# Embedding tower with three cross layers: a ninth split pair per chunk, fewer low parts on VectorE, layer 2 of chunk 0 around the second layer 0

## The chip, the cores and the metric

The kernel runs on one core of a Trainium2 chip. The metric is the device time of one execution in microseconds (us), as the median of several executions. A profile of one execution gives the times of single instructions. TensorE is PE in the rows (its weight loads are PEld), VectorE is DVE, ScalarE is ACT, GpSimd is POOL, SyncE is SP.

## What is computed

For each of 512 samples, 32 embedding rows of 16 numbers are gathered, one from each of 32 tables. Three cross layers follow, and then a small tower:

```
x0 = h = e                                   # 512 x 32 x 16
for i in range(3):
    z = (x0[:, :, None, :] * h[:, None, :, :]).reshape(B, F * G, E)
    y = relu(einsum('oc,bce->boe', W[i], z) + b[i][None, :, None])       # 128 outputs
    keep, h = (y[:, :64], y[:, 64:]) if i != 2 else (y, y)
    xs.append(keep)
z = sum(concatenate(xs, axis=1), axis=2)     # 512 x 256
h = maximum(concatenate([z, dense], axis=1) @ W_top1 + b_top1, 0)        # 512
h = maximum(h @ W_top2 + b_top2, 0)                                      # 256
y = h @ W_top3                                                           # 1
```

All of it is float32.

## The kernel before

The batch is cut into 16 chunks of 32 samples, so that a chunk has 32 x 16 = 512 columns. A layer of a chunk is cut into steps. A step (layer, chunk, k) is one product on VectorE of 128 partitions x 2048 (four tiles of 512 columns), written into one of five slots of z, and then two pairs of tiles on TensorE that add into one bank of PSUM. Layer 0 has one step, for its products are symmetric (the squares come apart, as zl_full, zl_high and zl_parts). Layers 1 and 2 have four steps each, k = 0 to 3. A layer's end is a ReLU on ScalarE: twice into the two halves of h1 or of h2 (h_even, h_odd by the chunk's parity), from which the next layer's products are made, and once into kept01 or kept2, which VectorE sums over the 16 components (L464).

A pair is multiplied in one of two ways. An unsplit pair (L646) is two float32 matmuls of 512 columns; the profile shows each as two MATMUL rows, so a pair is x4. A split pair (L659) is six matmuls of the type fp32r: ScalarE writes the high part of the products (z_high, L533), VectorE (L454) or GpSimd (L393) writes the low part (z_low, products minus high part), and TensorE adds high by high, high by low weights, and low by high. z_high and z_low have four slots. The table SPLIT names the pairs of layers 1 and 2 that are split, and both pairs of layer 0 are split too; chunk 0 has no split pair. BY_VECTOR names the pairs whose low part VectorE makes; the others are GpSimd's.

What stands on each engine is written out by hand. FIRST is the order of the steps after the first layer 0, and TURN is the order of nine steps that comes back for each chunk c: three steps of layer 1 of c, layer 0 of c + 1, the last step of layer 1 of c, the last two steps of layer 2 of c - 1, and the first two of layer 2 of c. `behind` puts a split pair on TensorE two steps behind its products, `lows` puts VectorE's low part one step behind them, and `outputs` says at which step ScalarE makes a layer's ReLUs. Each engine works through its list in order.

The data come in this way. GpSimd gathers rows from the tables (L380, eight gathers a chunk), SyncE stores them to x_scratch in DRAM, and loads them back spread over the partitions: x_pair (eight loads of 512 KB a chunk, from which layers 1 and 2 are made) and x_rep and x_rot (1.25 MB, for layer 0). Chunk 0 takes a short way: TensorE spreads the gathered rows with a matrix of ones and zeros (spread_first, L676), ScalarE copies one bank of the result to x_rep (L592), and VectorE makes the products from x_rep and the other banks (L474). ScalarE itself starts four of the eight x_pair loads of chunk 0, ahead of that copy. keep_warm (L680) puts small transposes without a use on TensorE, BUSY of them ahead of spread_first and WARM of them ahead of the first step of layer 1 and of layer 2 of chunk 0. Behind the last chunk come the three matrix products of the tower (L716 to L741), in split form for the first two.

## Time and profile before

| | |
|---|---|
| median of 3 executions | 553.5 us (552.7 to 554.1) |
| the profiled execution | 552.57 us, of which the span of the profile is 550.5 us |
| mean granted clock of TensorE in the profile | 0.978 |
| busy share of the span: PE, DVE, ACT, POOL | 90%, 80%, 43%, 50% |
| moved by DMA | 94.77 MB, 172 GB/s over the span |

Busy is the time in which an engine works on an instruction, without its waits. An engine at 90% can still be one that waits for another in each turn, so the rows of one turn say more than the shares.

### The profile page before, as it was taken

To read this page: it belongs to the slowest core of one execution; us is meant where nothing else is said; L and a number is where in the kernel's file an instruction comes from. 1 tells how busy PE (TensorE), PEld (TensorE's weight loads), DVE (VectorE), ACT (ScalarE), POOL (GpSimd) and SP (SyncE) were. 2 spreads that over 40 slices of the span, in tenths; PEclk is the share of its full clock that TensorE was granted. 3 is DMA by queue.
4 is the path that set the end of the run, shared out by engine and by line. 5 is a ranking of instruction groups with operands and counts; after the bars stand their busy time and mean duration, and the time that the engine had idled before them with its cause. 6 is when DMAs were issued, how large, how long until landed. Compare 5 with 4: busy or idle time off the path is not lost.

```text
span 550.5 us, 4609 instructions
## 1 busy us (share of the span) xinstructions
PE 496.9 (90%) x1552; PEld 287.3 (52%) x1552; DVE 441.6 (80%) x281; ACT 235.4 (43%) x300; POOL 276.6 (50%) x191
## 2 busy tenths in 40 slices
PE   0706997999999999999999999999999999999997
PEld 0503453555555555555555565555555555555455
DVE  1005679699898989898989898998989897979573
ACT  1004334354535445445455544545455455453332
POOL 5760219357484847483847567483848431414000
PEclk9957999999999999999999999999999999999999
DMA  7681997977979796979898998969696979470200
GB/s 245 125 217 48 237 239 150 241 173 193 208 179 207 179 209 173 215 193 195 189 201 177 215 176 210 206 182 209 179 207 178 207 178 217 88 154 0 84 1 0
DMA packets 58223, 94.77 MB, mean 172 GB/s; under 512 B 7844, under 2 KB 15012, under 8 KB 57944
## 3 DMA queue, kind: packets, MB, share of 16 engines
q1 hardware_dynamic: 50856, 90.82, 72.7%
q10 hardware_dynamic: 3248, 2.60, 2.0%
q0 software_dynamic: 4096, 1.06, 1.5%
q8 instruction: 12, 0.20, 0.2%
q14 instruction: 11, 0.09, 0.1%
HBM read 92.29 MB, written 2.10 MB: 171 GB/s over the span
## 4 chain that ended last, share of the span: by engine, by line
PE 36%; DVE 35%; issue 12%; ACT 6%; another core or an unknown queue 5%; DMA 4%; SPq 1%; ACTq 1%; DVEq 0%
DVE z L447 22%; PE acc L646 15%; PE acc L659 12%; DVE z_low L454 4%; DVE z L435 4%; PE x_bank L646 3%; DVE sum L464 3%; DVE zl_parts L459 2%; ACT z_high L533 2%; DMA x_pair<-x_scratch 2%; DMA dense_rows<-in_dense 2%; ACT h L554 2%; ACT kept L554 2%; PE acc L686 1%
## 5 line engine op out<-in xcount | busy, mean ns | idle before, releaser
L646 PE MATMUL acc<-z,w_direct 128*128 128x512 f32 x492 | 228.9, 600 | 15.2 <-DVE z L447 15.0
L393 POOL TENSOR_TENSOR z_low<-z,z_high 128x1024 fp32r<-128x1024 f32 x59 | 140.4, 2380 | 198.5 <-ACT z_high L533 198.2
L533 ACT ACTIVATE z_high<-z 128x1024 fp32r<-128x1024 f32 x120 | 125.2, 1056 | 174.5 <-DVE z L447 139.4
L380 POOL DMA_INDIRECT gathered<-in_table,row x128 | 135.9, 1062 | 35.3 <-issue 28.0
L646 PEld LDWEIGHTS acc<-z,w_direct 128*128 128x128 f32 x492 | 91.9, 191 | 115.2 <-issue 87.8
L447 DVE TENSOR_TENSOR z<-h,x_pair 128x2048 f32<-128x2048 f32 (+1 forms) x65 | 144.5, 2248 | 6.2 <-ACT h L554 6.2
L454 DVE TENSOR_TENSOR z_low<-z,z_high 128x1024 fp32r<-128x1024 f32 x61 | 79.8, 1308 | 26.5 <-ACT z_high L533 26.5
L659 PE MATMUL acc<-z_high,w_high 128*128 128x512 f32 x198 | 89.4, 532 | 0.0
L447 DVE TENSOR_TENSOR z<-h_odd,x_pair 128x2048 f32<-128x2048 f32 x32 | 71.8, 2282 | 12.2 <-ACT h_odd L554 12.2
L447 DVE TENSOR_TENSOR z<-h_even,x_pair 128x2048 f32<-128x2048 f32 (+1 forms) x33 | 71.9, 2217 | 10.1 <-ACT h_even L554 5.1
L646 PE MATMUL x_bank<-z,w_direct 128*128 128x512 f32 x172 | 79.1, 592 | 0.4 <-issue 0.4
L659 PE MATMUL acc<-z_high,w_low 128*128 128x512 f32 x198 | 61.9, 394 | 0.0
L659 PE MATMUL acc<-z_low,w_high 128*128 128x512 f32 x198 | 61.3, 390 | 0.0
L659 PEld LDWEIGHTS acc<-z_high,w_high 128*128 128x128 f32 x198 | 37.5, 189 | 35.5 <-issue 33.0
L646 PEld LDWEIGHTS x_bank<-z,w_direct 128*128 128x128 f32 x172 | 32.5, 189 | 31.8 <-issue 29.9
L554 ACT ACTIVATE h<-acc,columns 64x512 f32<-64x512 f32 x32 | 20.8, 652 | 50.5 <-PE acc L659 46.6
L659 PEld LDWEIGHTS acc<-z_low,w_high 128*128 128x128 f32 x198 | 37.2, 188 | 8.7
L659 PEld LDWEIGHTS acc<-z_high,w_low 128*128 128x128 f32 x198 | 37.1, 188 | 8.4
L435 DVE TENSOR_TENSOR z<-spare,x_rot 128x2048 f32<-128x2048 f32 x15 | 34.3, 2284 | 0.0
L554 ACT ACTIVATE kept<-acc,columns 64x512 f32<-64x512 f32 (+1 forms) x40 | 27.2, 681 | 6.7 <-PE acc L659 5.9
L686 PE MATMUL acc<-z 128*128 128x512 f32 x8 | 5.7, 877 | 20.5 <-DVE z L474 20.5
L464 DVE TENSOR_REDUCE sum<-kept 128x32 f32<-128x512 f32 x32 | 21.7, 677 | 2.0 <-ACT kept L554 2.0
(139 smaller groups left out, 244.0 us busy)
## 6 DMA issues: line engine op xcount, KB each, us to landing
x_pair<-x_scratch SPq DMA_DIRECT2D x124, 512.0 KB, 9.6
x_rot<-x_scratch SPq DMA_DIRECT2D x60, 256.0 KB
x_rep<-x_scratch SPq DMA_DIRECT2D x15, 256.0 KB
w_direct<-in_W SPq DMA_DIRECT2D x2, 1024.0 KB, 10.1
gathered<-in_table,row POOLq DMA_INDIRECT x128
x_scratch<-gathered SPq DMA_DIRECT2D x32, 64.0 KB
x_pair<-x_scratch ACTq DMA_DIRECT2D x4, 512.0 KB
x_pair<-in_W_top SPq DMA_DIRECT2D x2, 512.0 KB
```

Of the source, the lines that this page charges most:

```text
L380: pool.indirect_dma_start(gathered[:, c % X_SLOTS, j, :], None, table, bass.IndirectOffsetOnAxis(ap=rows.bitcast(U32), axis=0),).then_inc( ...
L393: nc.gpsimd.tensor_tensor(z_low[:, slot_of(pair)], products_of(pair), z_high[:, slot_of(pair)].bitcast(F32), ALU.subtract).then_inc(low_po ...
L435: nc.vector.tensor_tensor(z[:, step.group % Z_SLOTS], spare[:].unsqueeze(1).to_broadcast([P, GROUP, N]), x_rot[:], ALU.mult).then_inc(z_ma ...
L447: nc.vector.tensor_tensor(z[:, step.group % Z_SLOTS, first:end], h[:].unsqueeze(1).to_broadcast([P, end - first, N]), x_pair[:, chunk % 2, ...
L454: nc.vector.tensor_tensor(z_low[:, slot_of(pair)], products_of(pair), z_high[:, slot_of(pair)].bitcast(F32), ALU.subtract).then_inc(low_dv ...
L459: nc.vector.scalar_tensor_tensor(out=zl_parts[:], in0=zl_high[:].bitcast(F32), scalar=signs[:, 0:1], in1=zl_full[:], op0=ALU.mult, op1=ALU ...
L464: nc.vector.tensor_reduce(total[:, chunk * ROWS:(chunk + 1) * ROWS], kept.rearrange("p (b e) -> p b e", b=ROWS), AX.X, ALU.add).then_inc(m ...
L533: nc.scalar.activation(z_high[:, slot_of(pair)], products_of(pair), ACT.Copy).then_inc(high_made, 1)
L554: return nc.scalar.activation(dst, bank[rows, :], ACT.Relu, bias=bias[rows, layer:layer + 1])
L646: op = nc.tensor.matmul(bank_of(pair)[:], w_direct[:, first + i], products_of(pair)[:, i], start=i == 0 and pair is OPENS[pair.layer, pair ...
L659: op = nc.tensor.matmul(bank_of(pair)[:], w[:, at + i], zs[:, slot, i], start=part == i == 0 and pair is OPENS[pair.layer, pair.chunk], st ...
L686: op = nc.tensor.matmul(acc[0][:], w_sym[:, 2 * pair.i + i], products_of(pair)[:, i], start=pair.i == i == 0, stop=False)
```

## The change

Four things are changed together.

1. SPLIT has a seventh pair, (2, 3, 1), so nine pairs of a chunk are split instead of eight. BY_VECTOR loses (2, 1, 1), so VectorE makes three low parts a chunk instead of four, and GpSimd six instead of four. In the last chunk no pair of step (2, 15, 0) is split, and the last three pairs are VectorE's.
2. In FIRST, layer 2 of chunk 0 stands whole, two steps ahead of layer 0 of chunk 1 and two behind it; before, layer 0 of chunk 1 came first, and the last two steps of that layer 2 came within the next turn. `outputs` moves ScalarE's ReLUs of layer 0 one step later in each turn, and `behind` puts the layer 0 pairs of chunk 2 one step behind their products, as those of chunk 1.
3. At the start, ScalarE starts one of its four x_pair loads ahead of the copy to x_rep, and the other three behind the squares. The matrix sel is loaded as 32 rows instead of 128, last instead of first of ScalarE's first loads, into zeros that VectorE writes (128 x 1536 instead of 128 x 512). BUSY goes from 30 to 26, WARM from 22 to 25. Some small tensors (idx, dense_rows, wl_high) share the memory of larger ones, which makes room for the new weights.
4. In the tower, the second product runs m outside and k inside, so that its first bank is ready half way, and the last steps (the ReLU on VectorE, the third product and the copy of the result) run in two halves of 256 columns, in two banks.

```diff
-BUSY, WARM = 30, 22
+BUSY, WARM = 26, 25
-FIRST = [(1, 0, k) for k in range(GROUPS)] + [(0, 1, 0), (2, 0, 0), (2, 0, 1)]
+FIRST = [(1, 0, k) for k in range(GROUPS)] + [(2, 0, 0), (2, 0, 1), (0, 1, 0), (2, 0, 2), (2, 0, 3)]
-SPLIT = ((1, 0, 1), (1, 1, 1), (1, 2, 1), (2, 0, 1), (2, 1, 1), (2, 2, 1))
+SPLIT = ((1, 0, 1), (1, 1, 1), (1, 2, 1), (2, 0, 1), (2, 1, 1), (2, 2, 1), (2, 3, 1))
-BY_VECTOR = ((0, 0, 1), (1, 1, 1), (2, 0, 1), (2, 1, 1))
+BY_VECTOR = ((0, 0, 1), (1, 1, 1), (2, 0, 1))
...
-        if not chunk or of not in AT:
+        if not chunk or of not in AT or (layer, chunk, k) == (2, CHUNKS - 1, 0):
             return "tensor"
...
-    at = {(0, c): PLACE[2, c - 1, 0] if c >= 2 else PLACE[1, c, 0] for c in range(CHUNKS)}
-    at |= {(1, c): PLACE[2, c - 1, GROUPS - 1] if c else PLACE[2, 0, 0] for c in range(CHUNKS)}
+    at = {(0, c): PLACE[2, c - 1, 1] if c >= 2 else PLACE[1, c, 0] for c in range(CHUNKS)}
+    at |= {(1, c): PLACE[2, c - 1, GROUPS - 1] if c >= 2 else PLACE[2, c, 0] for c in range(CHUNKS)}
...
+    at[2, 0] = PLACE[1, 1, 1]
...
-            due[min(n + (1 if (pair.layer, pair.chunk) == (0, 1) else 2), len(PLAN) - 1)].append(pair)
+            due[min(n + (1 if pair.layer == 0 and pair.chunk <= 2 else 2), len(PLAN) - 1)].append(pair)
...
-            nc.vector.memset(x_first, 0.0).then_inc(first_zeroed, 1)
+            nc.vector.memset(x_rot[:, 0:3, :], 0.0).then_inc(first_zeroed, 1)
...
             act.wait_ge(x_stored[0], 32)
-            for k in range(GROUPS):
-                load_half(act, 0, k, 1)
+            load_half(act, 0, 0, 1)
             act.wait_ge(small_here, 16 * SMALL)
             act.wait_ge(spread, 1)
             nc.scalar.activation(x_rep[:], rep_bank[:], ACT.Copy).then_inc(first_copied, 1)
             squares(0)
+            for k in range(1, GROUPS):
+                load_half(act, 0, k, 1)
...
-            for k in range(4):
-                pe.wait_ge(hid1_rounded, k + 1)
-                for m in range(2):
...
+            for m in range(2):
+                for k in range(4):
...
+            for half, cols in enumerate(HALVES):
+                pe.wait_ge(hid2_dve, half + 1)
+                nc.tensor.matmul(out_bank[half][0:1, cols], wt3[:, 1:2], hid2[:, 1, cols], start=False,
+                                 stop=True).then_inc(top3_done, 1)
```

Three places show how the instructions move. Line numbers are those of each kernel, so L541 of the changed kernel is L533 of the one before.

The first place is ScalarE at the start, from the rounding of the dense rows to the first ReLU of layer 0 (h). Before:

```order
L586 ACTIVATE dense_high<-spare 51x512
L300 DMA x_pair<-x_scratch 64x4x512 x4
L592 ACTIVATE x_rep<-x_bank 128x512
L548 ACTIVATE zl_full<-x_rep 128x512
L550 ACTIVATE zl_high<-zl_full 128x512
L597 ACTIVATE w_high<-w_direct 128x256 x6
L554 ACTIVATE h<-acc,columns 64x512 x2
```

And in the changed kernel:

```order
L594 ACTIVATE dense_high<-spare 51x512
L305 DMA x_pair<-x_scratch 64x4x512
L599 ACTIVATE x_rep<-x_bank 128x512
L556 ACTIVATE zl_full<-x_rep 128x512
L558 ACTIVATE zl_high<-zl_full 128x512
L305 DMA x_pair<-x_scratch 64x4x512 x3
L606 ACTIVATE w_high<-w_direct 128x256 x7
L562 ACTIVATE h<-acc,columns 64x512 x2
```

Three of the four loads have moved from ahead of the copy to x_rep to behind the squares.

The second place is VectorE, from the products of layer 1 of chunk 0 (z<-h) to those of layer 1 of chunk 1 (z<-h again). z<-h_even is layer 2 of chunk 0, and z<-spare,x_rot is layer 0 of chunk 1. Before:

```order
L447 TENSOR_TENSOR z<-h,x_pair 128x2048 x3
L435 TENSOR_TENSOR z<-spare,x_rot 128x2048
L459 SCALAR_TENSOR_TENSOR zl_parts<-zl_high,signs,zl_full 128x512
L447 TENSOR_TENSOR z<-h_even,x_pair 128x1024 x2
L454 TENSOR_TENSOR z_low<-z,z_high 128x1024
L447 TENSOR_TENSOR z<-h_even,x_pair 128x2048
L464 TENSOR_REDUCE sum<-kept 128x32
L447 TENSOR_TENSOR z<-h,x_pair 128x2048 x3
```

And in the changed kernel:

```order
L452 TENSOR_TENSOR z<-h,x_pair 128x2048 x3
L452 TENSOR_TENSOR z<-h_even,x_pair 128x1024 x2
L452 TENSOR_TENSOR z<-h_even,x_pair 128x2048
L469 TENSOR_REDUCE sum<-kept 128x32
L440 TENSOR_TENSOR z<-spare,x_rot 128x2048
L464 SCALAR_TENSOR_TENSOR zl_parts<-zl_high,signs,zl_full 128x512
L452 TENSOR_TENSOR z<-h_even,x_pair 128x2048
L459 TENSOR_TENSOR z_low<-z,z_high 128x1024
L452 TENSOR_TENSOR z<-h_even,x_pair 128x2048
L452 TENSOR_TENSOR z<-h,x_pair 128x2048 x3
```

Two steps of layer 2 now stand ahead of layer 0 of chunk 1, and two more behind it, ahead of layer 1 of chunk 1.

The third place is ScalarE in a turn in the middle of the program, from the squares (zl_high) to the copy that serves the next layer 0 (spare). h_odd or h_even is the ReLU of layer 1, h that of layer 0, z_high a high part. Before:

```order
L550 ACTIVATE zl_high<-zl_full 128x512
L533 ACTIVATE z_high<-z 128x1024 x3
L554 ACTIVATE h_odd<-acc,columns 64x512 x2
L554 ACTIVATE kept<-acc,columns 64x512
L554 ACTIVATE h<-acc,columns 64x512 x2
L554 ACTIVATE kept<-acc,columns 64x512
L533 ACTIVATE z_high<-z 128x1024 x4
L554 ACTIVATE kept<-x_bank,columns 128x512
L541 ACTIVATE spare<-x_rep 128x512
```

And in the changed kernel:

```order
L558 ACTIVATE zl_high<-zl_full 128x512
L541 ACTIVATE z_high<-z 128x1024 x3
L562 ACTIVATE h_even<-acc,columns 64x512 x2
L562 ACTIVATE kept<-acc,columns 64x512
L541 ACTIVATE z_high<-z 128x1024 x2
L562 ACTIVATE h<-acc,columns 64x512 x2
L562 ACTIVATE kept<-acc,columns 64x512
L541 ACTIVATE z_high<-z 128x1024 x3
L562 ACTIVATE kept<-acc,columns 128x512
L549 ACTIVATE spare<-x_rep 128x512
```

Two high parts, of the new pair (2, 3, 1) and of (2, 0, 1), now stand ahead of the ReLU into h; before, (2, 0, 1) stood behind it.

## Rows read from the trace of the kernel before

**Rows 1.** The page: busy us, share of the span and instructions of each engine.

```profile
PE 496.9 (90%) x1552; PEld 287.3 (52%) x1552; DVE 441.6 (80%) x281; ACT 235.4 (43%) x300; POOL 276.6 (50%) x191
```

**Rows 2.** Busy us by engine in one turn: stretch, length, engines, granted clock, DMA share, GB/s.

```profile
287.80:317.13 29.33, 28.73 (x91) 16.71 (x89) 26.89 (x17) 14.50 (x18) 18.24 (x12) 1.00 0.89 195
```

**Rows 3.** Timeline, VectorE's first products of the first and last such turn: start, length.

```profile
111.82 2.28 DVE L447 TENSOR_TENSOR z<-h,x_pair 128x2048 f32<-128x2048 f32 x1
...
493.13 2.28 DVE L447 TENSOR_TENSOR z<-h,x_pair 128x2048 f32<-128x2048 f32 x1
```

**Rows 4.** Timeline of that one turn: in brackets the idle time before, and what ended it.

```profile
302.56 3.70 PE L646 MATMUL acc<-z,w_direct 128*128 128x512 f32 x8 [0.60 <-DVE z L447]
...
312.39 1.31 ACT L554 ACTIVATE h<-acc,columns 64x512 f32<-64x512 f32 x2 [2.68 <-PE acc L659]
...
314.32 1.99 ACT L533 ACTIVATE z_high<-z 128x1024 fp32r<-128x1024 f32 x2
...
315.39 1.23 DVE L454 TENSOR_TENSOR z_low<-z,z_high 128x1024 fp32r<-128x1024 f32 x1 [1.77 <-ACT z_high L533]
...
317.13 2.28 DVE L447 TENSOR_TENSOR z<-h,x_pair 128x2048 f32<-128x2048 f32 x1
```

**Rows 5.** The chain that ended last, in that turn: start, length, what.

```profile
306.26 1.38 PE acc L659 x6
307.64 1.72 PE acc L646 x4
```

**Rows 6.** Timeline, low parts and squares of VectorE beside low parts of GpSimd.

```profile
63.73 0.74 DVE L459 SCALAR_TENSOR_TENSOR zl_parts<-zl_high,signs,zl_full 128x512 fp32r<-128x512 f32 x1
...
88.86 2.41 POOL L393 TENSOR_TENSOR z_low<-z,z_high 128x1024 fp32r<-128x1024 f32 x1
88.89 2.93 DVE L459 SCALAR_TENSOR_TENSOR zl_parts<-zl_high,signs,zl_full 128x512 fp32r<-128x512 f32 x1
...
300.57 2.40 POOL L393 TENSOR_TENSOR z_low<-z,z_high 128x1024 fp32r<-128x1024 f32 x1
...
302.43 1.63 DVE L454 TENSOR_TENSOR z_low<-z,z_high 128x1024 fp32r<-128x1024 f32 x1
```

**Rows 7.** Timeline of the start.

```profile
19.42 2.93 ACTq L300 DMA_DIRECT2D x_pair<-x_scratch  x4
...
20.33 1.02 PE L676 MATMUL x_bank<-x_rot 128*128 128x512 f32 x2
...
43.82 0.60 ACT L592 ACTIVATE x_rep<-x_bank 128x512 f32<-128x512 f32 x1 [27.43 <-remote]
```

**Rows 8.** ScalarE's DMA queue from 22 to 26 us: packets, MB, share of 16 engines.

```profile
q10 hardware_dynamic: 271, 0.52, 66.6%
```

**Rows 9.** The same queue from 36 to 40 us.

```profile
q10 hardware_dynamic: 131, 0.24, 25.6%
```

**Rows 10.** Busy us in a stretch of the start, columns as in rows 2.

```profile
40.00:44.00 4.00, 0.00 (x0) 0.00 (x0) 0.00 (x0) 0.18 (x1) 0.00 (x0) 0.50 0.02 2
```

**Rows 11.** Timeline from layer 2 of chunk 0 to layer 1 of chunk 1.

```profile
69.47 2.36 DVE L447 TENSOR_TENSOR z<-h_even,x_pair 128x1024 f32<-128x1024 f32 x2 [4.99 <-issue]
...
70.84 3.67 PE L646 MATMUL x_bank<-z,w_direct 128*128 128x512 f32 x8 [0.43 <-issue]
...
75.08 0.68 DVE L464 TENSOR_REDUCE sum<-kept 128x32 f32<-128x512 f32 x1
...
78.96 6.69 DVE L447 TENSOR_TENSOR z<-h,x_pair 128x2048 f32<-128x2048 f32 x3 [3.21 <-ACT h L554]
```

**Rows 12.** Timeline of the end.

```profile
545.62 0.69 ACT L627 ACTIVATE x_pair<-acc,columns 128x512 f32<-128x512 f32 x1 [4.61 <-PE acc L734]
545.85 0.75 DVE L514 TENSOR_SCALAR x_pair<-acc,columns 128x512 f32<-128x512 f32 x1 [4.11 <-PE acc L734]
546.36 1.02 PE L739 MATMUL acc<-x_pair,columns 128*1 128x512 f32 x2 [0.55 <-ACT x_pair L627]
...
548.28 0.68 DVE L517 COPY x_pair<-acc 1x512 f32<-1x512 f32 x1 [1.68 <-PE acc L741]
```

More of the change, by code:

```diff
@@ L103, in plan @@
     order = FIRST + [(layer, c + offset, k) for c in range(1, CHUNKS + 1) for layer, offset, k in TURN
-                     if c + offset < CHUNKS]
+                     if c + offset < CHUNKS and (layer, c + offset, k) not in FIRST]
     return start, [step(*of) for of in order]
@@ L155 @@
             key=lambda pair: pair.split)
-LAST_SLOT = max((pair for step in PLAN for pair in step.by("vector", "pool") if pair.split % PAIR_SLOTS == 0),
-                key=lambda pair: pair.split)
-assert LAST_SLOT.chunk < CHUNKS - 1 and AT[SPLIT[1]] + 2 == 2 * N // P and SPLIT[1][0] == 1
+LAST_IN = sorted((pair for step in PLAN for pair in step.by("vector", "pool")), key=lambda pair: pair.split)[-PAIR_SLOTS:]
+SLOTS = [pair.split % PAIR_SLOTS for pair in LAST_IN]
+assert LAST_IN[0].chunk < CHUNKS - 1 and AT[SPLIT[1]] + 2 == 2 * N // P and SPLIT[1][0] == 1
 def flat(tiles):
@@ L219, in dlrm_tower @@
         wd_parts = sb("wd_parts", [COPIES * DENSE, N], F32R)
+        idx = x_pair[:, 1, 0, 0, 0:CHUNKS * GATHERS].bitcast(I32)
+        dense_rows = x_pair[:, 1, 0, 1, 0:BATCH // P * COPIES * DENSE].rearrange("p (t c e) -> p t c e", c=COPIES, e=DENSE)
+        wl_high = zl_high[:, 0:P]
         w0 = z[:, 2].rearrange("p t n -> p (t n)")[:, 0:(2 * GROUP + 1) * P].rearrange("p (t o) -> p t o", o=P)
@@ L236, in dlrm_tower @@
         wd = free[0:COPIES * DENSE, 10, :]
-        wt1_high, wt1_low = z_high[:, 0], z_low[:, 0]
+        wt1_high, wt1_low = z_high[:, SLOTS[0]], z_low[:, SLOTS[0]]
         wt2_high, wt2_low = [flat(w[:, 0:2 * N // P]) for w in (w_high, w_low)]
         sum01_high, sum01_low = zl_high[:], zl_parts[:]
-        sum2_high, sum2_low = z_high[:, 1, 0], z_low[:, 1, 0]
-        hid1_high, hid1_low = [parts[:, 2:4].rearrange("p s i n -> p (s i) n") for parts in (z_high, z_low)]
+        sum2_high, sum2_low = z_high[:, SLOTS[1], 0], z_low[:, SLOTS[1], 0]
+        hid1_high, hid1_low = [[parts[:, SLOTS[2 + m // 2], m % 2] for m in range(4)] for parts in (z_high, z_low)]
         acc = [psum("acc0"), psum("acc1"), psum("acc2")]
@@ L528, in _ @@
                 act.dma_start(dense_rows[:, :, i, :], dense.rearrange("(t p) e -> p t e", p=P)).then_inc(dense_here, 16)
+            act.wait_ge(first_zeroed, 1)
+            act.dma_start(sel[0:FIELDS], sel_in).then_inc(sel_here, 16)
             def high_part(pair):
@@ L612, in _ @@
                 if high is wt1_high:
-                    act.wait_ge(pairs_used, LAST_SLOT.split + 1)
+                    act.wait_ge(pairs_used, LAST_IN[0].split + 1)
                 if high is wt2_high:
@@ L756 @@
     takes = np.concatenate([np.arange(FIELDS).repeat(GROUP).reshape(1, P), near.reshape(GROUP, P) % FIELDS])
-    sel = (np.arange(P)[:, None, None] == takes).astype(np.float32)
+    sel = (np.arange(FIELDS)[:, None, None] == takes).astype(np.float32)
     signs = np.zeros((P, 4), np.float32)
```

52 lines of the change are left out of this document (24 added, 28 removed).

## The prediction

> **What bounds the kernel now.** The page comes first [rows 1]: TensorE is busy 90% of the span and VectorE 80%. Neither share says what a turn waits for, so next come the window of one turn and its timeline. Thirteen turns, from the first products of layer 1 at 111.82 us to those at 493.13 us, take (493.13 - 111.82) / 13 = 29.33 us each [rows 3]. In one of them TensorE is busy 28.73 us and VectorE 26.89 us [rows 2], and both wait. The reader is to see a loop in it [rows 4]: TensorE idles 0.60 us until VectorE's product lets it start at 302.56; it then closes layer 0 of the next chunk, for which ScalarE has waited 2.68 us when it starts the ReLU into h at 312.39; behind that ReLU and the copy to kept stand two high parts, at 314.32; VectorE, 1.77 us idle, waits for the first of them with its low part at 315.39, and only then makes the next turn's products at 317.13, although h was ready at 312.39 + 1.31 = 313.70. So a turn is TensorE's work plus a wait that goes round through VectorE and ScalarE.
>
> The start is the other large stretch. TensorE spreads the first rows at 20.33 us, and ScalarE copies them only at 43.82 us, after 27.43 us of idling that the trace puts down to "remote", which is no engine [rows 7]. By the code it waits only for that matmul's signal and for loads used long before. The loads of x_pair run in that time, four of them from ScalarE's own queue, which moved its first 0.52 MB (one load) by 26 us [rows 8] and still 0.24 MB between 36 and 40 us [rows 9]; from 40 us on DMA is almost still [rows 10].
>
> **The ninth split pair.** An unsplit pair takes 1.72 us, a split pair 1.38 us [rows 5]: 0.34 us less on TensorE in each turn, 28.73 - 0.34 = 28.39 us. ScalarE gets one more high part, about 1.0 us by the two in 1.99 us [rows 4], on its 14.50 us: hidden. VectorE loses one low part of 1.23 us [rows 4]: 26.89 - 1.23 = 25.66 us. GpSimd gets two more of 2.40 us [rows 6]: 18.24 + 4.80 = 23.0 us of some 28, in order with its gathers. A low part there has two steps, about 6 us, until TensorE takes it, and needs 1.0 + 2.4 us; two of them follow each other at most, so they are in time by about 2 us. If they were not, TensorE would wait in each turn by what is missing.
>
> **The high parts ahead of the ReLU.** The high part of (2, 0, 1) now stands ahead of the ReLU into h, so VectorE no longer waits 1.77 us for it. Together with the low part that goes, VectorE has 3.0 us less between two products of layer 1, and TensorE's 0.60 us of idling goes. The ReLU itself is not later: the high part ahead of it needs a product made some 4 us after layer 1 closed, TensorE closes layer 0 only about 4.7 us after (one pair of 1.72, two of 1.38 and the squares' matmul). What is late next is TensorE alone. The turn then lies between 28.2 (the 0.2 us by which a wait lengthens the first matmul behind it goes too) and 28.73 us (all of the gain lost to new waits); I take 28.3, near the sum of the pairs. Thirteen turns: 13 x (29.33 - 28.3) = 13.4 us less, with bounds of 7.8 and 14.7.
>
> What speaks against it is the port that VectorE and GpSimd share. Where VectorE's squares began just behind a low part of GpSimd, they took 2.93 us instead of 0.74, until that one had ended and 0.5 us more; a low part took 1.63 us instead of 1.23 in the same way [rows 4, 6]. The Trainium skill ("SBUF — State Buffer", "Who interferes with whom") says that a VectorE instruction with two inputs in SBUF and a GpSimd instruction that reads SBUF exclude each other for their whole length. The trace agrees, 2.93 us against 0.74. With six low parts there instead of four, three low parts and the squares of VectorE can meet one in each turn. In the turn shown that costs about 0.5 us; laid out step by step, the new order gives about 0.9 us, and VectorE has 28.3 - 25.7 = 2.6 us to spare, so I take it as hidden.
>
> **The start.** Moving three loads behind the squares can take all of ScalarE's wait or none of it, for the trace does not say what ends it. None is the lower bound. The upper one is a copy at 20.33 plus half of 1.02, about 20.9 us: 22.9 us earlier. Between them: the wait ended some 6 us after ScalarE's queue had run dry near 38 us; with one load in that queue, done at 26 us [rows 8], the same 6 us give 32.0 us, 11.8 us earlier. I take this, as the row that ties the wait to something that changes. The three loads then start at about 34 us; the four of 2.1 MB took from 22 to 38 us, so each is in some 3 to 4 us after the one before, ahead of its products, 2.2 us apart from about 43 us. If not, VectorE waits there for 2 to 3 us.
>
> The smaller load of sel and the fewer transposes are ahead of that wait and cost or bring 0.5 us at most; I count nothing.
>
> The new order of the first steps, worked out from the end of the first layer 1: TensorE starts layer 2 at 70.84 and does two steps of 2 x 1.72 us, to 77.7 [rows 5, 11]. VectorE starts at 69.47 and makes (2,0,0) and (2,0,1), the sum of 0.68, layer 0, the squares and (2,0,2): 69.47 + 2.36 + 2.2 + 0.6 + 2.2 + 0.7 + 2.2 = 79.7. TensorE waits 2 us for it, does it and the layer 0 pairs of chunk 1 (3.4 + 3.0), to 86.2; two ReLUs (1.3 us by their row [rows 4]) let layer 1 of chunk 1 start near 87.8, against 78.96 before [rows 11], but with two steps of layer 2 done that came later. From there three products, a low part, layer 0, the squares and the fourth product bring 100.7, TensorE closes layer 1 at 105.6 (3.4 + 1.4), ReLUs 107.1, and two products, a low part and a sum bring the first products of the regular turns to 113.4, against 111.82 [rows 3]. About 2 us lost, with bounds of 0 and 5 (the waits of VectorE for layer 0 and 2, 4.99 and 3.21 us now [rows 11], are what can be won or lost).
>
> **The end.** The ReLU on ScalarE at 545.62 and the matmul at 546.36 [rows 12] move under the second half of the tower's matmuls, and VectorE, TensorE and VectorE work on halves: 0.75 + 0.86 + 0.68 us after each other become about 0.4 + 0.5 + 0.4 + 0.4. From ScalarE's start behind the second product, 545.62, to the end of the copy, 548.28 + 0.68 = 548.96, is 3.3 us [rows 12]; after, about 2.3. The last split pairs take 0.3 us less. Together 1.3 us less, bounds 0 and 2.
>
> **The sum**, against the profiled execution's own 552.57 us: 552.6 - 13.4 - 11.8 + 2 - 1.3 = 528.1. The median of the runs shown is 553.5, 0.9 above it; so 529.
>
> **Rivals.** The wait at the start is not moved: 552.6 - 13.4 + 2 - 1.3 = 539.9, as a median 541. For it: the loads of SyncE and the gathers go on as before, and the trace names no load as the releaser. The Trainium skill ("DMA: Bandwidth & Descriptors", "Issuing engines are not separate DMA queues") says that transfers started by different engines run on the same 16 DMA engines, and that starting them elsewhere saves only the time of issue. No run here shows yet what moving them does; by that rule the time is this rival's.
>
> The wait goes altogether: 552.6 - 13.4 - 22.9 + 2 - 1.3 = 517.0, as a median 518. For it: nothing the code waits for is late, and ScalarE's own four loads stand right ahead. Against it: one load and SyncE's four still run there.
>
> Slower: the shared port. If VectorE's low parts and squares met GpSimd's in each turn and waited 2.2 us each, as once they did (2.93 - 0.74), four meetings would be 8.8 us. VectorE has 2.6 us to spare; from 3.7 us on, the turn is longer than 29.33 us. At 5 us it is 25.7 + 5 = 30.7 us, and with the wait at the start unmoved the time is 552.6 + 13 x 1.4 + 0.7 = 571.5, as a median 572. Against it: the 0.5 us of the turn shown, and that a wait of VectorE shifts the next meeting.
>
> **How the numbers follow.** The forecast, with the wait shortened, has a chance of 0.42; the wait unmoved 0.27; the wait gone 0.25; the port, and what else may make it slower or the same, 0.06. The time is the forecast's, 529. The range takes in the two other cases with the turns' bounds on the inner side: 516 to 544. The forecast's own range is 522 to 537. A difference of 0.3%, 1.7 us, is about what can be told from none here. The three cases are all faster by more than that: faster 0.94, same 0.02, slower 0.04.
>
> **What would show it.** In the profile of the changed kernel: first products of layer 1 about 28.3 us apart, with no idle time of TensorE before the fourth step of layer 1, and VectorE's low part of (2, 0, 1) starting without waiting for a high part; GpSimd busy 23 us a turn; the copy to x_rep near 32 us, and which DMA ends just before; layer 1 of chunk 1 some 44 us after that copy (35 now: 78.96 - 43.82), with layer 2 of chunk 0 done. Low parts of VectorE of 2 us or more in each turn, or TensorE waiting for GpSimd's, would make the turns wrong; a copy near 21 or 44 us would make the start wrong.

## The result, and the profile after

The changed kernel takes 542.7 us (median of 8 executions, 540.6 to 544.6) against 553.7 us (8 executions, 552.4 to 554.4): a ratio of 0.9805, 95% interval 0.9783 to 0.9828. It is 11.0 us faster, where 24.5 were forecast; the time lies near that of the first rival, 541. The profiled execution took 542.4 us, with a span of 540.6 (550.5 before).

Between the points that the prediction used, the span of before and of after divides so (VectorE's first and last regular products of layer 1 and the end of the copy are [rows 3, 12]; for after they stand below):

| stretch | before, us | after, us | difference | forecast |
|---|---|---|---|---|
| to the copy to x_rep | 43.82 | 39.17 | -4.65 | -11.8 |
| from there to VectorE's first product | 0.72 | 6.46 | +5.74 | 0 |
| from there to the regular turns | 67.28 | 70.20 | +2.92 | +2 |
| thirteen turns | 381.31 | 365.16 | -16.15 | -13.4 |
| from there to the end | 55.83 | 58.04 | +2.21 | -1.3 |
| sum | | | -9.9 | -24.5 |

The engines of the whole span, as in [rows 1]: GpSimd works 73.7 us more, as two low parts a chunk more must bring.

```profile
PE 488.5 (90%) x1586; PEld 293.1 (54%) x1586; DVE 436.3 (81%) x270; ACT 252.7 (47%) x315; POOL 350.3 (65%) x219
```

One turn, columns as in [rows 2]: TensorE is busy for the whole of it, 28.11 us of 28.11.

```profile
284.19:312.30 28.11, 28.11 (x94) 17.14 (x92) 26.36 (x16) 15.72 (x20) 23.56 (x15) 1.00 0.92 215
```

VectorE in that turn and at the ends of the thirteen turns, as in [rows 3, 4]. The low part ahead of the products at 284.19 no longer waits for a high part, and the matmuls of the fourth step (299.72) have no idle time in brackets. The squares' parts, started under a low part of GpSimd, take 1.79 us.

```profile
115.83 2.28 DVE L452 TENSOR_TENSOR z<-h,x_pair 128x2048 f32<-128x2048 f32 x1
...
282.47 1.22 DVE L459 TENSOR_TENSOR z_low<-z,z_high 128x1024 fp32r<-128x1024 f32 x1
...
293.54 2.38 POOL L398 TENSOR_TENSOR z_low<-z,z_high 128x1024 fp32r<-128x1024 f32 x1 [0.72 <-ACT z_high L541]
...
294.68 1.79 DVE L464 SCALAR_TENSOR_TENSOR zl_parts<-zl_high,signs,zl_full 128x512 fp32r<-128x512 f32 x1 [0.47 <-ACT zl_high L558]
...
299.72 3.59 PE L655 MATMUL acc<-z,w_direct 128*128 128x512 f32 x8
...
480.99 2.28 DVE L452 TENSOR_TENSOR z<-h,x_pair 128x2048 f32<-128x2048 f32 x1
```

The start, as in [rows 7]. TensorE spreads the first rows at 17.55 us; ScalarE's copy comes at 39.17 and VectorE's first product at 45.63, both after idling that ends by "remote". Each of the five matmuls gives a signal: the copy needs the first, the four products need the others. So the copy moved, and the wait did not end: it went on at VectorE. GpSimd issues its last gather of an unbroken row of 30 at 40.24.

```profile
17.55 1.10 PE L685 MATMUL x_bank<-x_rot 128*128 128x512 f32 x2
...
39.17 0.60 ACT L599 ACTIVATE x_rep<-x_bank 128x512 f32<-128x512 f32 x1 [24.60 <-remote]
...
40.24 0.94 POOL L385 DMA_INDIRECT gathered<-in_table,row  x1 [0.30 <-issue]
...
45.63 1.35 DVE L479 TENSOR_TENSOR z<-x_rep,acc 128x512 f32<-128x512 f32 x2 [30.29 <-remote]
...
47.50 0.68 DVE L479 TENSOR_TENSOR z<-x_rep,h_odd 128x512 f32<-128x512 f32 x1
```

The first steps, as in [rows 11]. VectorE idles 7.85 us until layer 1 of chunk 0 is through, TensorE 1.78 us for the third step of layer 2, and VectorE 4.27 us for layer 0 of chunk 1.

```profile
70.21 4.55 DVE L452 TENSOR_TENSOR z<-h_even,x_pair 128x1024 f32<-128x1024 f32 x3 [7.85 <-ACT h_even L562]
...
80.47 3.70 PE L655 MATMUL x_bank<-z,w_direct 128*128 128x512 f32 x8 [1.78 <-DVE z L452]
...
88.64 6.69 DVE L452 TENSOR_TENSOR z<-h,x_pair 128x2048 f32<-128x2048 f32 x3 [4.27 <-ACT h L562]
```

The end: TensorE behind the last layer 1, then VectorE's sum of the last layer 2 and the last copy, which answers to [rows 12].

```profile
507.15 5.34 PE L655 MATMUL acc<-z,w_direct 128*128 128x512 f32 x8 [2.21 <-DVE z L452]
...
525.28 0.69 DVE L469 TENSOR_REDUCE sum<-kept 128x32 f32<-128x512 f32 x1
...
538.62 0.41 DVE L524 COPY x_pair<-h_odd 1x256 f32<-1x256 f32 x1
```

The stretches around it, columns as in [rows 2]: behind the wait of 2.21 us the granted clock is 0.53 and 0.62.

```profile
507.00:509.00 2.00, 1.85 (x3) 0.85 (x4) 2.00 (x2) 0.00 (x0) 1.80 (x1) 0.53 0.04 8
509.00:511.00 2.00, 2.00 (x4) 0.85 (x3) 2.00 (x3) 1.06 (x1) 0.00 (x0) 0.62 0.00 0
511.00:513.00 2.00, 2.00 (x7) 1.13 (x6) 2.00 (x2) 0.00 (x0) 0.00 (x0) 1.00 0.00 0
```

In the kernel before, at the same place, the wait is 0.49 us and the clock is whole. The sum of the last layer 2 starts at 534.36 there.

```profile
517.77 1.95 PE L646 MATMUL acc<-z,w_direct 128*128 128x512 f32 x4 [0.49 <-DVE z L447]
...
518.00:520.00 2.00, 2.00 (x6) 0.98 (x6) 2.00 (x2) 0.86 (x2) 0.00 (x0) 1.00 0.00 1
...
534.36 0.69 DVE L464 TENSOR_REDUCE sum<-kept 128x32 f32<-128x512 f32 x1 [2.02 <-ACT kept L554]
```

### The profile page after: what moved, and what is told of

Read it like the earlier page. It is cut to its first block, busy times and chain, and to the rows that moved or that the text cites. A ratio compares the mean times of both kernels' runs of the same rounds, so it can differ in the third digit from the quotient of the medians.

```text
span 540.6 us, 4722 instructions
## 1 busy us (share of the span) xinstructions
PE 488.5 (90%) x1586; PEld 293.1 (54%) x1586; DVE 436.3 (81%) x270; ACT 252.7 (47%) x315; POOL 350.3 (65%) x219
## 4 chain that ended last, share of the span: by engine, by line
PE 80%; another core or an unknown queue 6%; DMA 4%; DVE 4%; SPq 2%; issue 1%; ACTq 1%; ACT 1%; DVEq 0%
PE acc L655 34%; PE acc L668 25%; PE x_bank L655 9%; PE x_bank L668 7%; DMA x_scratch<-gathered 3%; DVE z L452 2%; DMA x_rot<-x_scratch 1%; PE acc L695 1%; SPq L305 1%; ACTq L536 1%; DVE z L440 1%; PE acc L673 1%; PE acc L689 1%; DVE zl_parts L464 0%
## 5 line engine op out<-in xcount | busy, mean ns | idle before, releaser
L398 POOL TENSOR_TENSOR z_low<-z,z_high 128x1024 fp32r<-128x1024 f32 x87 | 207.9, 2391 | 125.6 <-ACT z_high L541 123.7
L655 PE MATMUL acc<-z,w_direct 128*128 128x512 f32 x464 | 216.6, 598 | 11.0 <-DVE z L452 10.9
L541 ACT ACTIVATE z_high<-z 128x1024 fp32r<-128x1024 f32 x134 | 141.3, 1057 | 173.6 <-DVE z L452 95.0
L385 POOL DMA_INDIRECT gathered<-in_table,row x128 | 142.2, 1111 | 32.7 <-issue 24.5
L668 PE MATMUL acc<-z_high,w_high 128*128 128x512 f32 x212 | 95.8, 533 | 0.0
L452 DVE TENSOR_TENSOR z<-h_even,x_pair 128x2048 f32<-128x2048 f32 (+1 forms) x33 | 71.9, 2220 | 13.4 <-ACT h_even L562 13.0
L655 PE MATMUL x_bank<-z,w_direct 128*128 128x512 f32 x144 | 67.0, 593 | 1.9 <-DVE z L452 1.8
L459 DVE TENSOR_TENSOR z_low<-z,z_high 128x1024 fp32r<-128x1024 f32 x47 | 59.7, 1272 | 8.5 <-ACT z_high L541 8.5
L655 PEld LDWEIGHTS x_bank<-z,w_direct 128*128 128x128 f32 x144 | 27.0, 189 | 27.7 <-issue 22.8
L464 DVE SCALAR_TENSOR_TENSOR zl_parts<-zl_high,signs,zl_full 128x512 fp32r<-128x512 f32 x16 | 26.7, 1667 | 5.4 <-ACT zl_high L558 5.4
L668 PE MATMUL x_bank<-z_high,w_high 128*128 128x512 f32 x56 | 28.7, 592 | 0.0
```

What stands on the lines that cost most here:

```text
L385: pool.indirect_dma_start(gathered[:, c % X_SLOTS, j, :], None, table, bass.IndirectOffsetOnAxis(ap=rows.bitcast(U32), axis=0),).then_inc( ...
L398: nc.gpsimd.tensor_tensor(z_low[:, slot_of(pair)], products_of(pair), z_high[:, slot_of(pair)].bitcast(F32), ALU.subtract).then_inc(low_po ...
L452: nc.vector.tensor_tensor(z[:, step.group % Z_SLOTS, first:end], h[:].unsqueeze(1).to_broadcast([P, end - first, N]), x_pair[:, chunk % 2, ...
L459: nc.vector.tensor_tensor(z_low[:, slot_of(pair)], products_of(pair), z_high[:, slot_of(pair)].bitcast(F32), ALU.subtract).then_inc(low_dv ...
L464: nc.vector.scalar_tensor_tensor(out=zl_parts[:], in0=zl_high[:].bitcast(F32), scalar=signs[:, 0:1], in1=zl_full[:], op0=ALU.mult, op1=ALU ...
L541: nc.scalar.activation(z_high[:, slot_of(pair)], products_of(pair), ACT.Copy).then_inc(high_made, 1)
```

## The experiments

Three questions were put: what ends the wait at the start, what the turn's gain is made of, and why the first steps and the end take longer. Ratios are to the kernel before, measured on the same chip. All but one of the fifteen kernels are edits of the changed kernel.

### What ends the wait at the start

**All x_pair loads behind the copy.** SyncE's four loads of chunk 0 get `sp.wait_ge(first_copied, 1)`, and

```diff
-            load_half(act, 0, 0, 1)
...
-            for k in range(1, GROUPS):
+            for k in range(GROUPS):
```

> The changed kernel, but all eight loads of x_pair for chunk 0 (SyncE's four and ScalarE's four) start behind the copy to x_rep. In the changed kernel the copy stood at 39.17 us and VectorE's first product at 45.63, though TensorE's spreading matmuls stand at 17.5 to 22. Theory A, the burst of these loads holds the signals of the spreading matmuls back: with no load before it the copy comes at about 18.6 us, VectorE's first product within 1 us of it, and layer 1 of chunk 0 some 20 us earlier unless it waits for the loads, which then last about 16 us: between 525 and 530 us. Theory B, the gathers that GpSimd issues one behind the other until 41 us hold them back: the copy stays near 39 us, and with the loads behind it layer 1 of chunk 0 waits for them some 5 to 10 us: 548 us or more. Theory C, the signals come late because TensorE goes idle behind these matmuls: as B.

Measured: 546.2 us, ratio 0.9851 (0.9820 to 0.9882). With none of the loads running, the wait is as long:

```profile
45.00 0.60 ACT L599 ACTIVATE x_rep<-x_bank 128x512 f32<-128x512 f32 x1 [30.43 <-remote]
```

The loads, moved behind it, are then waited for (VectorE idles 3.77 us until 56.13), and the time is 2 us under what theory B had. Theory A falls.

**ScalarE's loads alone behind the copy.** The same edit without SyncE's wait.

> The changed kernel, but ScalarE starts all four of its loads behind the squares, none ahead of the copy to x_rep (the change had one ahead, the kernel before four). The prediction's theory, that the wait ends some 6 us after ScalarE's own queue has run dry: with nothing in that queue the copy comes by about 24 us at the latest, and the time is some 10 us or more under the 542.7 us of the changed kernel. Theory A, all loads of the burst count: SyncE's four remain, the copy moves by 0 to 5 us, to 34 to 39 us. Theories B and C (gathers, idle TensorE): the copy stays at 39 us and the time within 2 us of 542.7, or up to 3 us over it where the later load is waited for.

Measured: 544.4 us, ratio 0.9824 (0.9784 to 0.9864). The copy does come earlier, at 31.53, but VectorE then gets one signal after the other until 46.5, and the time is that of the changed kernel within its interval. Nor is the earlier copy this edit's doing: two kernels below, which keep the one load ahead (the split pairs as before, the old order), have the copy at 31.78 and 31.90. The prediction's theory, that the wait hangs on ScalarE's queue, falls here:

```profile
37.42 0.69 DVE L479 TENSOR_TENSOR z<-x_rep,acc 128x512 f32<-128x512 f32 x1 [21.77 <-remote]
42.27 0.69 DVE L479 TENSOR_TENSOR z<-x_rep,acc 128x512 f32<-128x512 f32 x1 [4.17 <-remote]
46.47 0.69 DVE L479 TENSOR_TENSOR z<-x_rep,h_even 128x512 f32<-128x512 f32 x1 [3.52 <-remote]
```

**The gathers of chunks 1 and 2 behind the copy.**

```diff
             for c in range(AHEAD):
+                if c == 1:
+                    pool.wait_ge(first_copied, 1)
                 for j in range(GATHERS):
```

> The changed kernel, but GpSimd gathers the rows of chunks 1 and 2 only behind the copy to x_rep; until then it issues the eight gathers of chunk 0 and no more. Theory B, the row of gathers holds the signals of the spreading matmuls back: the copy comes at about 18.6 us instead of 39.17, VectorE's first product within 1 us of it, and layer 1 of chunk 0 then waits for the loads of x_pair until about 35 us: 525 to 532 us. Theory A, the burst of x_pair loads does it: the copy moves by a few us at most (the gathers take a small share of the DMA engines), and the time stays at 540 to 545 us. Theory C, TensorE's idling does it: copy and time unchanged, 540 to 545 us.

Measured: 527.7 us, ratio 0.9519 (0.9495 to 0.9543). The copy follows its matmul by 1.1 us, and what ends its idling is now TensorE's matmul by name. Theory B holds. But the wait comes back in part: the gathers now run as one row of 22 from 20.2 to 47.5 us. TensorE's matmuls run in it as they should until 42.3 us; from then on those of layer 1 stand apart, until past the row's end:

```profile
18.22 1.02 PE L687 MATMUL x_bank<-x_rot 128*128 128x512 f32 x2
...
19.34 0.60 ACT L601 ACTIVATE x_rep<-x_bank 128x512 f32<-128x512 f32 x1 [4.70 <-PE x_bank L687]
...
34.32 7.96 PE L657 MATMUL acc<-z,w_direct 128*128 128x512 f32 x17 [1.48 <-issue]
...
43.13 0.59 PE L657 MATMUL acc<-z,w_direct 128*128 128x512 f32 x1 [0.85 <-issue]
...
46.08 0.59 PE L657 MATMUL acc<-z,w_direct 128*128 128x512 f32 x1 [2.37 <-issue]
...
46.51 0.94 POOL L385 DMA_INDIRECT gathered<-in_table,row  x1 [0.30 <-issue]
...
49.08 1.01 PE L657 MATMUL acc<-z,w_direct 128*128 128x512 f32 x1 [2.41 <-issue]
```

**120 transposes behind the spreading matmuls.**

```diff
             spread_first()
+            keep_warm(acc[0], 120)
             start()
```

> The changed kernel, but 120 more transposes without a use stand on TensorE behind the spreading matmuls (about 14 us by the 0.12 us of one in the rows), ahead of the first products. Theory C, the signals of the spreading matmuls come late because TensorE goes idle behind them: with work behind them the copy comes at about 18.6 us, or at the end of the transposes near 36 us at the latest; then the time falls by 3 to 15 us. Theories A and B (loads, gathers): the copy stays at 39 us, VectorE's first product at 45 us, and the time within 2 us of 542.7, as the transposes lie in an idle stretch.

Measured: 554.1 us, ratio 1.0014 (0.9999 to 1.0029). The transposes behind the matmuls do not bring their signals. What all theories had missed: the transposes don't run either. Eleven run at once, the next eleven take from 25.1 to 45 us, and the other 98 run when the copy comes, 13.34 us that then lie on the path. So it is not the signal alone that is held, but TensorE.:

```profile
22.65 1.43 PE L689 MATMUL acc<-ident 128*128 128x128 f32 x11
25.10 0.27 PE L689 MATMUL acc<-ident 128*128 128x128 f32 x1 [1.02 <-issue]
...
44.76 0.37 PE L689 MATMUL acc<-ident 128*128 128x128 f32 x1 [1.73 <-issue]
46.16 13.34 PE L689 MATMUL acc<-ident 128*128 128x128 f32 x98 [1.03 <-issue]
46.24 0.60 ACT L599 ACTIVATE x_rep<-x_bank 128x512 f32<-128x512 f32 x1 [31.45 <-remote]
```

Theory C (TensorE goes idle) is not ruled out by this edit, for TensorE stays idle here as well. The one before rules it out: there the gathers alone were changed, and the signal came in 1.1 us.

**Four loads ahead again, as before.** The forecast rested on this edit.

```diff
-            load_half(act, 0, 0, 1)
+            for k in range(GROUPS):
+                load_half(act, 0, k, 1)
...
-            for k in range(1, GROUPS):
-                load_half(act, 0, k, 1)
```

> The changed kernel with the one edit undone on which the forecast rested: ScalarE starts all four of its x_pair loads ahead of the copy to x_rep again. Theory of the prediction, the load's place sets the copy: four loads ahead cost some 11.8 us, 554 us. Theory B, the row of gathers sets it and the loads do not: the copy lies somewhere between 31 and 46 us, as in all kernels with that row of gathers, the last of the spread signals near 44 to 47 us, and the time at 541 to 545 us.

Measured: 544.1 us, ratio 0.9824 (0.9800 to 0.9848); copy at 44.92, VectorE's first product at 46.34. The moved loads bring nothing that can be told.

**The length of the row of gathers.** In the first, chunk 3's gathers each wait for a step (`wait_made(pool, step)`), which leaves a row of 24; in the second, chunk 2's wait too (`wait_made(pool, PLAN[j // 2])`), which leaves 16.

> The changed kernel with a shorter row of gathers: chunk 3's wait for the steps, so that 24 instead of 30 follow each other without a pause (3.7 to about 33.5 us instead of 41.2). Theory B, the end of the row sets when TensorE's signals come (in the kernels with 28 to 30 gathers the last of the four products that wait for them stood 4.6 to 7.0 us behind the row's end): that product at 38 to 41 us instead of 47.5, the first ReLU 7 to 9 us earlier, 534 to 537 us. Rival, the signals come at a time that has nothing to do with the row's length (44 to 48 us in all those kernels): 541 to 545 us.

> As the last, and chunk 2's gathers wait for the first products of layer 1: 16 gathers follow each other, until about 23.5 us. Theory B, the row's end sets it: the last product that waits for TensorE's signals at 24 to 31 us, 17 to 23 us earlier, and 522 to 528 us. Rival, from some number of gathers on the wait is there whole and below it gone: either as the kernel with all paced (last product at 22.2 us, 521.6 us) or as the changed one (542.7 us).

Measured: 535.1 us, ratio 0.9660 (0.9628 to 0.9693), and 526.1 us, ratio 0.9500 (0.9485 to 0.9515). The last gather of the row and the last of VectorE's four products, with 24 gathers:

```profile
32.70 0.95 POOL L385 DMA_INDIRECT gathered<-in_table,row  x1 [0.30 <-issue]
...
39.71 0.68 DVE L481 TENSOR_TENSOR z<-x_rep,h_odd 128x512 f32<-128x512 f32 x1
```

With 16:

```profile
23.04 0.94 POOL L385 DMA_INDIRECT gathered<-in_table,row  x1 [0.30 <-issue]
...
29.41 0.68 DVE L483 TENSOR_TENSOR z<-x_rep,h_odd 128x512 f32<-128x512 f32 x1
```

So the fourth product stands 6.1 and 5.4 us behind the end of the row (47.50 - 41.18 = 6.3 in the changed kernel; 5.5 to 7.5 in the eight others with 28 to 30 gathers, the kernel before among them). The wait goes with the row's length and is neither whole nor gone. In the six kernels whose first row has only 8 gathers, done by 14 to 15 us, the copy stands 1.1 to 1.7 us behind its matmul's start.

**The kernel before, with the gathers paced.** Chunk 1's gathers wait for the copy, chunk 2's for the first products of layer 1, chunk 3's for the next steps.

> The kernel before, changed only in the pace of GpSimd's first gathers (chunk 1 behind the copy to x_rep, chunk 2 behind the first products of layer 1, chunk 3 behind the next steps). Theory B, the row of gathers alone makes the long wait at the start, whatever the change: the copy comes at about 20 us instead of 43.82, the first ReLU of layer 1 at about 46 us instead of 68.3 (it was 45.8 in the changed kernel so paced), and the time is 553.6 - 22, about 531. Rival, it is the changed start (one load ahead, the smaller sel, fewer transposes) that makes the pacing work: 545 us or more.

Measured: 537.9 us, ratio 0.9723 (0.9701 to 0.9745), 16.3 us less. The copy comes at 22.67, released by its matmul: the wait belongs to the kernel before as well. That it isn't 22 us less is the old order of the first steps (below): layer 1 of chunk 0 could not be handed on before 52.4 us, since ScalarE stands first in its order at layer 0 of chunk 1, whose rows land at 47 us. The pacing is also incomplete here: 20 gathers still follow each other from 23.5 to 48.4 us, and TensorE's transposes ahead of layer 2 stand apart at its end (2.32 and 2.79 us of idling, at 49.01 and 52.06).

### What the turn's gain is made of

**The split pairs as before** (eight, VectorE making four low parts):

```diff
-SPLIT = ((1, 0, 1), (1, 1, 1), (1, 2, 1), (2, 0, 1), (2, 1, 1), (2, 2, 1), (2, 3, 1))
+SPLIT = ((1, 0, 1), (1, 1, 1), (1, 2, 1), (2, 0, 1), (2, 1, 1), (2, 2, 1))
...
-BY_VECTOR = ((0, 0, 1), (1, 1, 1), (2, 0, 1))
+BY_VECTOR = ((0, 0, 1), (1, 1, 1), (2, 0, 1), (2, 1, 1))
```

> The changed kernel with the split pairs as before: eight a chunk, VectorE making four low parts, the last chunk as before; the ReLUs of layer 0 stay one step later. The turn is 28.11 us in the changed kernel (TensorE busy all of it) and 29.33 before. Theory of the prediction, the later ReLU alone takes TensorE's wait away and the pair is worth its 0.34 us: turn 28.45 us, 13 x 0.34 = 4.4 us more, about 547 us. Rival, the wait went because VectorE has a low part of 1.23 us less: it comes back, the turn is 28.7 to 29.1 us, 550 to 555 us.

Measured: 546.2 us, ratio 0.9870 (0.9850 to 0.9891). The turn is 28.46 us, all of it TensorE's work, so the pair is worth 0.35 us a turn, and VectorE's extra low part does not bring the wait back:

```profile
286.90:315.36 28.46, 28.46 (x90) 16.81 (x89) 27.19 (x17) 14.67 (x19) 18.33 (x12) 1.00 0.90 198
```

**ScalarE's ReLU of layer 0 a step earlier, as before:**

```diff
-    at = {(0, c): PLACE[2, c - 1, 1] if c >= 2 else PLACE[1, c, 0] for c in range(CHUNKS)}
+    at = {(0, c): PLACE[2, c - 1, 0] if c >= 2 else PLACE[1, c, 0] for c in range(CHUNKS)}
```

> The changed kernel with ScalarE's ReLUs of layer 0 a step earlier in each turn, as before; the nine split pairs stay. Theory of the prediction, the later ReLU is what takes TensorE's wait of 0.60 us and the long first matmul away: the turn goes from 28.11 to some 28.6 to 28.9 us, 6 to 10 us more, 549 to 553 us. Rival, VectorE's low part that went is enough, since it had 1.13 us more between two products of layer 1: the turn stays at 28.11 us and the time at 542 to 544 us.

Measured: 556.9 us, ratio 1.0064 (1.0039 to 1.0089): slower than the kernel before, with nine split pairs. The turn is 29.0 us (from VectorE's products at 296.95 to those at 325.95), and both waits of [rows 4] are back, as long as they were:

```profile
311.38 3.70 PE L655 MATMUL acc<-z,w_direct 128*128 128x512 f32 x8 [0.62 <-DVE z L452]
...
324.21 1.23 DVE L459 TENSOR_TENSOR z_low<-z,z_high 128x1024 fp32r<-128x1024 f32 x1 [1.78 <-ACT z_high L541]
```

So the place of one ReLU is worth 0.9 us of the 1.22 a turn (with eight split pairs the same place is worth 29.33 - 28.46 = 0.87); the split pair is the rest. In the profiled executions this kernel is 15.6 us slower than the changed one: the thirteen turns take 11.0 us more, the regular turns begin 6.4 us later, and the end takes 1.8 less. The 6.4 us at the start and in the first turns were not followed further.

### The first steps

**The old order in the changed kernel** (`FIRST`, the ReLUs of chunk 0 and the layer 0 pairs of chunk 2 as before).

```diff
-FIRST = [(1, 0, k) for k in range(GROUPS)] + [(2, 0, 0), (2, 0, 1), (0, 1, 0), (2, 0, 2), (2, 0, 3)]
+FIRST = [(1, 0, k) for k in range(GROUPS)] + [(0, 1, 0), (2, 0, 0), (2, 0, 1)]
```

> The changed kernel with the order of the first steps as before: layer 0 of chunk 1 ahead of layer 2 of chunk 0, whose last two steps come in the next turn (its ReLUs and the layer 0 pairs of chunk 2 as before too). From the first ReLU of layer 0 to the ReLU of layer 1 of chunk 2 it is 84.3 us in the changed kernel and 80.4 before. Theory, the new order costs these 3.9 us: the old order gives some 80.4 and a time of 538 to 540 us. Rival, the difference comes from the other edits of this stretch (more split pairs at low parts on GpSimd, ReLUs one step later) and the new order costs nothing: 542 to 544 us. What the prediction had: 2 us, so 540.7.

Measured: 534.0 us, ratio 0.9645 (0.9623 to 0.9668), better than either theory. From the first ReLU to the first regular products it takes 106.67 - 49.16 = 57.5 us, in the changed kernel 115.83 - 51.99 = 63.8: the new order costs 6.3 us. Another 2.8 us are a start that ended sooner, with 28 gathers in the row instead of 30 (ReLU at 49.16 instead of 51.99). With the old order:

```profile
49.16 1.32 ACT L561 ACTIVATE h<-acc,columns 64x512 f32<-64x512 f32 x2 [11.75 <-PE acc L698]
...
106.67 2.29 DVE L451 TENSOR_TENSOR z<-h,x_pair 128x2048 f32<-128x2048 f32 x1 [0.20 <-ACT h L561]
```

In the changed kernel, where the regular products at 115.83 stand above:

```profile
51.99 1.32 ACT L562 ACTIVATE h<-acc,columns 64x512 f32<-64x512 f32 x2 [7.31 <-PE acc L699]
```

**Paced gathers in the changed kernel.** Chunk 1's gathers wait for the copy, chunk 2's for the first products of layer 1, chunk 3's for the next steps.

> The changed kernel with GpSimd's first gathers spread out: chunk 1's eight behind the copy to x_rep, chunk 2's two at a time behind each of the first four products of layer 1 (chunk 0), chunk 3's one behind each of the next steps. With chunks 1 and 2 merely held behind the copy, TensorE's matmuls of layer 1 of chunk 0 stood with gaps of 0.9 to 2.4 us between 42.3 and 51.3 us, again while a row of gathers ran (20.2 to 47.5 us). Theory B, rows of gathers one behind the other hold TensorE's signals and matmuls: paced, these gaps go, layer 1 of chunk 0 closes at about 46 us instead of 54.9, and the time is 527.7 - 9, about 519. Rival: the gaps come from the loads of x_pair, x_rep and x_rot that run from 40 to 56 us, or from loads that are missing: they stay, 526 to 529 us.

Measured: 521.6 us, ratio 0.9422 (0.9400 to 0.9445). The copy stands at 19.07 us and layer 1 of chunk 0 is through at 45.57, with no matmuls standing apart in it; VectorE waits 2.30 and 1.78 us there, the second time for a load of x_pair.

```profile
19.07 0.60 ACT L605 ACTIVATE x_rep<-x_bank 128x512 f32<-128x512 f32 x1 [4.59 <-PE x_bank L691]
...
45.57 1.32 ACT L568 ACTIVATE h_even<-acc,columns 64x512 f32<-64x512 f32 x2 [17.64 <-issue]
```

**Paced gathers and the old order.**

> The changed kernel with the paced gathers (521.6 us) and the old order of the first steps together. The old order alone brought the stretch from the first ReLU of layer 0 to the ReLU of layer 1 of chunk 2 from 84.3 to 78.4 us. Theory, the two do not touch each other: 521.6 - 5.9 = 515.7 us. Rival, with the early start the loads of chunk 1 are not there when the old order wants them (layer 0 of chunk 1 comes sooner in it): 518 to 522 us.

Measured: 523.1 us, ratio 0.9423 (0.9400 to 0.9445), no better than with the new order and 7.4 us above the theory: the rival holds, 1.1 us above its range. With the early start the rows of chunk 1 come too late for the old order, and ScalarE, which stands at them in its list, makes the ReLU of layer 1 only behind them, at 53.43:

```profile
48.34 0.60 ACT L554 ACTIVATE spare<-x_rep 128x512 f32<-128x512 f32 x1 [18.34 <-DMA x_rot<-x_scratch]
...
53.43 1.32 ACT L567 ACTIVATE h_even<-acc,columns 64x512 f32<-64x512 f32 x2
```

So the new order loses 6.3 us where the start is late, and nothing that can be told where it is early.

### The end

**The last pair of layer 2 of chunk 14 unsplit,** with paced gathers, first in the old order and then in the new:

```diff
-        if not chunk or of not in AT or (layer, chunk, k) == (2, CHUNKS - 1, 0):
+        if not chunk or of not in AT or (layer, chunk, k) in ((2, CHUNKS - 1, 0), (2, CHUNKS - 2, GROUPS - 1)):
```

> As the kernel with paced gathers and old order, and the last pair of layer 2 of chunk 14 unsplit. In the changed kernel TensorE idles 2.21 us behind the last layer 1 (0.49 before), since the split pair that took the place of an unsplit one is done two steps later. Theory, with both pairs of that step ready at once TensorE has 1.72 us more work in that wait and 1.38 less behind it, for a pair 0.34 us longer: 1.4 us less than the kernel without this edit. Rival, the end waits for ScalarE's and VectorE's parts there: the same within 0.5 us.

> The kernel with paced gathers and the new order of the first steps (521.6 us), and the last pair of layer 2 of chunk 14 unsplit. In the changed kernel TensorE waits 2.21 us behind the last layer 1 (0.49 before), and its next eight matmuls take 5.34 us at a granted clock of 0.53 to 0.62, where eight take 3.59 elsewhere. Theory, with one more unsplit pair in that wait it is 0.49 us again, the clock stays whole, and 1.7 + 1.7 - 0.3 = 3.1 us go: 518.5 us. Rival, ScalarE's and VectorE's work at the end takes the place of it: 520.5 to 522 us.

Measured: 519.7 us, ratio 0.9381 (0.9369 to 0.9393), 3.4 less than without the edit instead of 1.4, since the clock had been left out of that sum; and in the new order 518.6 us, ratio 0.9368 (0.9346 to 0.9390), 3.0 less than without it. The wait is 0.49 us and the eight matmuls take 3.67 instead of 5.34 us, at a whole clock (in the new order):

```profile
485.91 3.67 PE L661 MATMUL acc<-z,w_direct 128*128 128x512 f32 x8 [0.49 <-DVE z L458]
...
486.00:488.00 2.00, 2.00 (x5) 0.94 (x6) 2.00 (x2) 0.01 (x1) 0.00 (x0) 1.00 0.03 8
```

This kernel is the fastest of all, 24.1 us under the changed one and 35.3 under the one before (553.9 us beside it).

## Why the prediction was wrong

**The start is the step that failed.** The prediction had "the wait ended some 6 us after ScalarE's queue had run dry" and took 11.8 us from it. The 6 us were a coincidence: the row of gathers, too, ended near 40 us. The copy came 4.65 us earlier, but VectorE's first product 1.09 us later; VectorE's last product, for which layer 0 waits, stands at 47.50 us in the changed kernel, at 47.08 without any load in ScalarE's queue and at 48.22 without any load at all; with four loads ahead again the time was 544.1 us. What showed instead is a wait that goes with the row of gathers: with that row cut from 30 to 24 and 16 the last product came at 39.71 and 29.41 us. Of the 14.6 us by which the profiled span falls short of the forecast, 12.9 are this step. The rival "the wait at the start is not moved" gave 541 and had the start right. That its time is so near the measured one is in part luck: the turns gave 2.75 us more than it had, and the end, the first steps and the start together took 5.5 more. The rule of the Trainium skill that stood behind it ("DMA: Bandwidth & Descriptors", "Issuing engines are not separate DMA queues") agrees with the runs: where the loads are started made no difference that can be told, 542.7, 544.1 and 544.4 us with one, four and none ahead.

The gathers were in the profile: GpSimd's row of 28 in the kernel before runs until 39.95 us, about as long as the loads. The prediction names it in a half-sentence, for its first rival, and gives it no part in the sum. Also the rows of TensorE at 20.33 were read as work done. The Trainium skill ("Perfetto Trace Analysis", "Tensor Engine Instruction (MATMUL, LD_WEIGHTS)") says that the end of a matmul's row is estimated and that its signal goes out later, once PSUM has acknowledged the writes. The trace agrees that a row's end is not the time of its signal: the copy stands 21.6 us behind the start of its matmul's row in the changed kernel, and 1.1 us behind it with the gathers of chunks 1 and 2 held back.

**The turn** was right in both steps and too small in size. The pair was to bring 0.34 us and brings 0.35. The ReLU's place was to take TensorE's 0.60 us and does; alone it is worth 0.9. The turn is 28.11 us, 0.09 under the lower bound: with the old eight pairs and no wait TensorE is busy 28.46 us, so 0.27 of the 28.73 were matmuls lengthened by waits, not 0.2. Over thirteen turns 16.15 us instead of 13.4. GpSimd's 23.56 us a turn (23.0 forecast) are no bound, and TensorE waits for none of its low parts. The port cost VectorE 1.79 - 0.74 = 1.05 us a turn where 0.9 were counted, hidden as said. The Trainium skill's rule on the shared port ("SBUF — State Buffer", "Who interferes with whom") agrees with that row.

**The new order** was to cost 2 us, bounds 0 and 5; by the table it is 2.92. But it stands for two things: the order costs 6.3 us, and the other edits give 3 back (from the first ReLU to the regular products 60.6 us in the kernel before, 57.5 with the other edits alone). The working had VectorE at layer 2 of chunk 0 from 69.47 on, which is right (70.21), and missed that the old order had filled the wait ahead of it with layer 0 of chunk 1: VectorE now idles 7.85 us there, before 4.99, and does that work later.

**The end** was mis-sized, with the wrong sign. The halves brought 0.85 us (14.60 to 13.75 from VectorE's last sum of layer 2 to the end of the copy), 1.0 was forecast. The part ahead of it was counted as 0.3 us less and is 3.06 more: the ninth pair takes from TensorE the unsplit work with which it bridged the wait behind the last layer 1. The wait grows from 0.49 to 2.21 us, 1.72 more, and eight matmuls at a half clock take 5.34 instead of 3.67, 1.67 more. With the last pair unsplit both go, 3.0 us.

**The slower rival**, the shared port, did not come about: no wait of TensorE in the turn.

## What to carry to other kernels

A wait that the trace puts to no engine is tested, before a gain is booked on it, against everything that lasts as long, engines that nobody waits for included. Where a row of indirect gathers can be paced, TensorE's first results need not wait for its end; that was worth 21 us here, more than the whole change. An order of steps that waits better at a late start need not be better at an early one, so the start is settled first. And a pair that is made cheaper by a later step is left as it was where its work bridges a wait.
